# A graph network on one core: the weighted sums of the group in front move from the end of a turn to its middle

## The chip, the cores and the metric

The kernel runs on one core of a Trainium2 chip. The metric is the device time of one execution in microseconds. Three runs gave 2112.01, 2111.43 and 2106.19 us; the median is 2111.43 us.

## What is computed

The graph has 3125 nodes with 64 features and 103125 edges, sorted by target, each with 32 features. Two layers follow one another. The first is attention with two heads; cut to what matters:

```python
q, k, v = (h @ Wq + bq), (h @ Wk + bk), (h @ Wv + bv)   # per node, 2 heads of 64
e = edge_attr @ We
alpha = sum(q[tgt] * (k[src] + e), -1) / 8
ex = exp(alpha - segment_max(alpha, tgt)[tgt])
agg = segment_sum(ex / segment_sum(ex, tgt)[tgt] * (v[src] + e), tgt)
out = agg @ Wp + bp + x
x1 = layernorm(x + out + gelu(layernorm(out) @ W1 + b1) @ W2 + b2)
```

The second passes `relu([x1[src], x1[tgt], edge_attr] @ mW1 + mb1) @ mW2 + mb2` along each edge, sums it by target, and runs an update network and a layer norm on each node.

## The kernel before, in words

The edges are cut into 202 groups of 512 (`G`), four blocks `j` of 128 edges each. A group touches a window of 32 target nodes (`W`) that starts at `base`. Eight groups stand in a ring of buffers (`RING`, `z`, `idx`, `tgt`). The engines run the same list of groups, each in its own written order, tied by semaphores.

In the first layer a group g passes these steps:

- SyncE (SP) loads the source and target numbers and the edge features (`load_edges1`, L423 to L425). For the slot to be free it waits until group g - 8 has had its weighted sums (`s_agg`).
- GpSimd (POOL) fetches the source rows with four indirect transfers (`gather_group`, L455), one per block.
- TensorE (PE) turns the four blocks over (`transpose_rows`, L657), and ScalarE (ACT) copies them out of PSUM (`copy_rows`, L785, `zT`).
- PE makes the scores of the four blocks (`scores`, L667, two matmuls for each block in the trace). VectorE (DVE) masks them (`mask_scores`, L865, `SM`) and takes the maximum over the blocks (L873, `folded`).
- PE turns `folded` over (`turn_scores`, L674), DVE takes column maxima (L879), PE spreads them (`spread_maxima`, L679), and DVE forms the new maxima and the exponents (`new_maxima`, L891 to L901, `XE`).
- ACT takes the exponential (`weights`, L789, `E`).
- PE makes the weighted sums (`window_sums`, L689, eight matmuls in the trace), and DVE adds them to `acc` (`add_sums`, L910 and L915).

A turn of PE with number `off` spans three groups: it turns over the scores of group `off`, makes the scores of group `off + 1`, transposes the rows of group `off + 2` and takes the weighted sums of group `off - 1`. `window_sums` waits for the weights `E` of its group and for the sum of the group ahead of it to be in `acc`:

```python
pe.wait_ge(s_e, at(it, off) + 1)
if past(it, off, 1):
    pe.wait_ge(s_acc, at(it, off))
```

DVE's turn is: `mask_scores(off)`, `column_maxima(off)`, `add_sums(off - 2)`, `mark_others(off + 1)` (L857), `new_maxima(off)`. ACT's turn is `weights(off)`, then `copy_rows(off + 2)`.

Eight turns make one pass of a hardware loop (`later`). At its head each engine loads window bases into registers (`bases_of`; on PE one load for eight turns). A pass also carries the work of two tiles of 125 nodes, whose sums are complete (`nodes`). On PE this work stands behind a turn: `tile_turn` (L557) behind turn 0, `tile_first` (L565) behind turn 1, `tile_second` (L573) behind turn 3, `tile_turn_output` and `tile_heads` (L603, L488) behind turn 5, `tile_target` (L612) behind turn 6. `tile_first` waits for an ACT copy (L561), `tile_target` for two of them (L607, L608); ACT does these copies behind `copy_rows` of the same turn. DVE normalizes two tiles in turns 5 and 7.

The second layer has the same ring and its own turns. Its gathers begin when the last rows of the first layer are in memory.

Of the kernel before, what the change touches and what calls it, by code (L numbers as in the profile page):

```python
# [60 lines left out]
def slot(off):  # L61
    return off % RING
# [7 lines left out]
def at(it, off):  # L70
    return it * RING + off


def past(it, off, n):

    return not isinstance(it, int) or at(it, off) >= n


def build(nc, x, src, dst, ea, Wq, bq, Wk, bk, Wv, bv, We, Wp, bp, ln1_g, ln1_b, ln2_g, ln2_b, W1, b1, W2, b2,
          mW1, mb1, mW2, mb2, uW1, ub1, uW2, ub2, out):  # L80
    with ExitStack() as ctx:
# [566 lines left out]
        def first_edges_tensor(pe, r, first):  # L648
            def transpose_rows(it, off, js):
                s, g = slot(off), at(it, off)  # L650
                if 0 in js:
                    pe.wait_ge(s_gath1[s], gathered(r, it, off))
                    pe.wait_ge(s_ea1[s], 16 * (uses(it, off) + 1))
                    if past(it, off, 2):
                        pe.wait_ge(s_ztc, g - 1)
                for j in js:
                    last = nc.tensor.transpose(p_zt[0:P, off % 2, j * P:(j + 1) * P], z[:, s, j, :],  # L657
                                               ident[:, :])
                if J - 1 in js:
                    last.then_inc(s_zt, 1)  # L660

            def scores(it, off, js, base):

                if 0 in js:
                    pe.wait_ge(s_ztc, at(it, off) + 1)
                for j in js:
                    last = nc.tensor.matmul(p_s[:, :, 0, j, :], zT[0:ZF, off % 2, j * P:(j + 1) * P],  # L667
                                            queryT[0:ZF, :, bass.ds(base, W)], start=True, stop=True)
                if J - 1 in js:
                    last.then_inc(s_sc, 1)  # L670

            def turn_scores(it, off):
                pe.wait_ge(s_fold, at(it, off) + 1)
                nc.tensor.transpose(p_smt[:, 0:P], folded[:, off % 2, :], ident[:, :]).then_inc(s_smt, 1)  # L674

            def spread_maxima(it, off):

                pe.wait_ge(s_cm, at(it, off) + 1)
                nc.tensor.transpose(p_bc[:, 0:P], wide(colmax[:, off % 2:off % 2 + 1], [P, P]),  # L679
                                    ident[:, :]).then_inc(s_bc, 1)  # L680

            def window_sums(it, off):
# [4 lines that stand above are left out]
                e = E[:, off % 2, 0:HEADS * J * W].rearrange("p (h j n) -> p h j n", h=HEADS, j=J)  # L687
                for j in range(J):
                    last = nc.tensor.matmul(p_agg[0:ZF, 0:HW], z[:, slot(off), j, 0:ZF], e[:, :, j, :],  # L689
                                            start=(j == 0), stop=(j == J - 1))  # L690
                last.then_inc(s_agg, 1)

            def turn(it, off, base=None, rows=True):

                turn_scores(it, off)
                if base is not None:
                    scores(it, off + 1, [0], base)
                if rows:  # L700
                    transpose_rows(it, off + 2, [0])
                if base is not None:
                    scores(it, off + 1, [1], base)
                spread_maxima(it, off)
                if base is not None:
                    scores(it, off + 1, [2], base)
                if rows:
                    transpose_rows(it, off + 2, [1])
                if base is not None:
                    scores(it, off + 1, [3], base)  # L710
                if rows:
                    transpose_rows(it, off + 2, [2, 3])
                if past(it, off, 1):
                    window_sums(it, off - 1)

            def nodes(it, off, new, old):

# [23 lines left out]
            for off in range(RING):  # L741
                turn(0, off, b[off + 1])

            def later(it, old):
                b = bases_of(nc.tensor, base_i, at(it, 1), RING)
                for off in range(RING):
                    turn(it, off, b[off])
                    if first:
                        nodes(it, off, True, old)
# [8 lines left out]
            with nc.tensor.Fori(2 if first else 1, STEPS) as it:  # L758
                later(it, True)
            b = bases_of(nc.tensor, base_i, at(STEPS, 1), 1)  # L760
            turn(STEPS, 0, b[0], rows=False)
            if first:
                tile_turn(pe, LAST_T - 1)
# [793 lines left out]
```

## Time and profile before

| | |
|---|---|
| median of three runs | 2111.43 us |
| the profiled execution: its time, its span | 2112.66 us, 2110.8 us |
| PE busy | 1732.7 us, 82% |
| DVE busy | 1000.9 us, 47% |
| ACT busy | 430.7 us, 20% |
| POOL busy | 1540.7 us, 73% |
| mean granted clock of TensorE | 0.658 of full speed |
| first turn of the first layer, first gather of the second | 62.31 us, 1076.28 us |

Times in the rows are counted from the start of the span. In a timeline each row has the start and the duration in microseconds, the engine, the line, the operation with its tiles, the number of instructions merged, and in brackets the idle time of the engine ahead of it and what ended it. The start of a turn of PE is the start of its L674. A PE row that merges matmuls ends with the last one's end, and the next matmul starts before that end, as they are pipelined.

### The profile page before, as it was taken

What the parts mean: (1) busy time and instruction counts of PE and PEld (TensorE: products, weight loads), DVE (VectorE), ACT (ScalarE), POOL (GpSimd) and SP (SyncE); (2) the same over time, 40 slices, a digit from 0 to 9 for tenths busy, and PEclk for the clock granted to TensorE, in tenths of its full rate; (3) what the DMA queues carried; (4) which work ended last, traced back from release to release, by engine and by line L of the source; (5) the groups of instructions that cost most, each with busy time, mean ns of one, the idle gap of its engine ahead of it and who ended that gap; (6) DMA issues with size and microseconds to landing.
All of it is one profiled execution on the core that took longest, in us unless ns stands there. A gap on an engine that the chain in (4) does not pass through costs nothing.

```text
span 2110.8 us, 42174 instructions
## 1 busy us (share of the span) xinstructions
PE 1732.7 (82%) x10678; PEld 1570.2 (74%) x10679; DVE 1000.9 (47%) x4061; ACT 430.7 (20%) x861; POOL 1540.7 (73%) x1630
## 2 busy tenths in 40 slices
PE   5898888888888888888858888888878878888787
PEld 2797788788877887888747777777767767777676
DVE  5676667667667666666732222222222222223232
ACT  3322232232232232232211111111111111111110
POOL 5677777777777777777647777777777777777774
PEclk9997555555555555555557667766767777766775
DMA  3222222222222222222122222222222222222221
GB/s 74 39 43 43 43 41 43 42 42 43 43 43 42 43 42 42 43 43 41 35 39 44 45 43 45 43 44 45 45 43 45 44 45 46 43 43 46 43 46 21
DMA packets 410384, 91.14 MB, mean 43 GB/s; under 512 B 373500, under 2 KB 384385, under 8 KB 410342
## 3 DMA queue, kind: packets, MB, share of 16 engines
q0 software_dynamic: 51712, 53.06, 13.1%
q1 hardware_dynamic: 347816, 34.20, 12.0%
q10 hardware_dynamic: 10814, 3.41, 0.7%
q8 instruction: 15, 0.25, 0.0%
q14 instruction: 27, 0.22, 0.0%
HBM read 86.43 MB, written 4.04 MB: 43 GB/s over the span
## 4 chain that ended last, share of the span: by engine, by line
POOL 53%; issue 23%; PE 13%; DVE 6%; DMA 3%; DVEq 0%; POOLq 0%; SPq 0%; ACT 0%; ACTq 0%
POOL z L455 53%; PE banks L667 3%; PE banks L689 3%; PE banks L657 2%; DMA z<-source_rows,idx 2%; DMA tgt<-in_dst_dram 1%; PE banks L1506 1%; PE banks L674 1%; PE banks L679 1%; PE banks L488 1%; DVE folded L873 0%; DVE SM L865 0%; DVE tile_deviation L516 0%; DVE kept L910 0%; SPq L423 0%
## 5 line engine op out<-in xcount | busy, mean ns | idle before, releaser
L455 POOL DMA_INDIRECT z<-source_rows,idx x1616 | 1532.4, 948 | 544.9 <-issue 481.8
L1192 DVE COPY zT<-banks 128x512 f32<-128x512 f32 x202 | 139.8, 692 | 728.9 <-PE banks L1083 618.1
L667 PEld LDWEIGHTS banks<-queryT,zT 97*128 97x128 f32 x1616 | 425.8, 327 | 4.6 <-issue 3.4
L1083 PE MATMUL banks<-ident,z 128*128 128x128 f32 x808 | 263.3, 377 | 189.7 <-DMA z<-source_rows,idx 143.3
L667 PE MATMUL banks<-queryT,zT 97*128 x1616 | 416.2, 361 | 2.8 <-issue 2.8
L657 PE MATMUL banks<-ident,z 128*128 128x128 f32 x808 | 295.6, 418 | 74.0 <-DMA z<-source_rows,idx 70.7
L1083 PEld LDWEIGHTS banks<-ident,z 128*128 128x128 f32 x808 | 179.5, 242 | 215.5 <-issue 153.0
L1110 PEld LDWEIGHTS banks<-z,hid 128*128 128x128 f32 x1616 | 311.3, 268 | 20.7 <-ACT hid L1153 2.8
L1110 PE MATMUL banks<-z,hid 128*128 128x32 f32 x1616 | 324.6, 314 | 1.4 <-ACT hid L1153 0.3
L1092 PE MATMUL banks<-Wg,zT 128*128 128x128 f32 x1616 | 323.9, 363 | 0.0
L1153 ACT ACTIVATE hid<-banks 128x512 f32<-128x512 f32 x202 | 120.6, 597 | 898.7 <-PE banks L1092 867.8
L689 PEld LDWEIGHTS banks<-E,z 128*97 128x97 f32 x1616 | 287.1, 275 | 0.8 <-issue 0.8
L1092 PEld LDWEIGHTS banks<-Wg,zT 128*128 128x128 f32 x1616 | 283.8, 263 | 0.0
L689 PE MATMUL banks<-E,z 128*97 128x64 f32 x1616 | 283.0, 352 | 0.1
L657 PEld LDWEIGHTS banks<-ident,z 128*128 128x128 f32 x808 | 197.9, 274 | 93.6 <-DMA z<-source_rows,idx 82.4
L789 ACT ACTIVATE E<-XE 128x320 f32<-128x320 f32 x202 | 94.9, 470 | 709.5 <-DVE XE L896 692.0
L879 DVE TENSOR_REDUCE colmax<-banks 128x1 f32<-128x128 f32 x202 | 58.7, 291 | 171.3 <-PE banks L674 171.0
L674 PE MATMUL banks<-ident,folded 128*128 128x128 f32 x202 | 85.9, 425 | 60.3 <-issue 48.1
L873 DVE TENSOR_REDUCE folded<-SM 128x64 f32<-128x256 f32 x202 | 120.6, 597 | 6.9
L785 ACT COPY zT<-banks 97x512 f32<-97x512 f32 x202 | 114.6, 567 | 11.8 <-PE banks L657 11.8
L1102 PEld LDWEIGHTS banks<-z,ones 128*1 128x1 f32 x1616 | 69.7, 94 | 51.5 <-issue 50.1
L674 PEld LDWEIGHTS banks<-ident,folded 128*128 128x128 f32 x202 | 49.8, 247 | 73.4 <-issue 57.9
(174 smaller groups left out, 1543.1 us busy)
## 6 DMA issues: line engine op xcount, KB each, us to landing
z<-in_edge_attr_dram SPq DMA_DIRECT2D x404, 64.0 KB, 2.3
z<-source_rows,idx POOLq DMA_INDIRECT x1616, 2.4
idx<-in_src_dram SPq DMA_DIRECT2D x404, 2.0 KB
tgt<-in_dst_dram SPq DMA_DIRECT2D x404, 2.0 KB
Wg<-target_rows SPq DMA_DIRECT2D x202, 16.0 KB
target_rows<-tile_targets ACTq DMA_DIRECT2D x25, 62.5 KB
source_rows<-X ACTq DMA_DIRECT2D x24, 31.2 KB
out_dram<-tile_out ACTq DMA_DIRECT2D x24, 31.2 KB
```

What stands on the lines that cost most here:

```text
L455: nc.gpsimd.indirect_dma_start(z[:, s, j, 0:D], None, table[:, :], bass.IndirectOffsetOnAxis(ap=idx[:, s, j:j + 1].bitcast(U32), axis=0)). ...
L657: last = nc.tensor.transpose(p_zt[0:P, off % 2, j * P:(j + 1) * P], z[:, s, j, :], ident[:, :])
L667: last = nc.tensor.matmul(p_s[:, :, 0, j, :], zT[0:ZF, off % 2, j * P:(j + 1) * P], queryT[0:ZF, :, bass.ds(base, W)], start=True, stop=True)
L674: nc.tensor.transpose(p_smt[:, 0:P], folded[:, off % 2, :], ident[:, :]).then_inc(s_smt, 1)
L689: last = nc.tensor.matmul(p_agg[0:ZF, 0:HW], z[:, slot(off), j, 0:ZF], e[:, :, j, :], start=(j == 0), stop=(j == J - 1))
L785: nc.scalar.copy(zT[0:ZF, off % 2, :], p_zt[0:ZF, off % 2, :]).then_inc(s_ztc, 1)
L873: nc.vector.tensor_reduce(folded[:, off % 2, 0:HW].rearrange("p (h n) -> p h n", h=HEADS), SM[:, off % 2, :, :, :].rearrange("p h j n -> p ...
L1083: last = nc.tensor.transpose(p_zt[:, off % 2, j * P:(j + 1) * P], z[:, s, j, :], ident[:, :])
L1092: last = nc.tensor.matmul(p_pre[:, off % 2, j * HID:(j + 1) * HID], zT[:, off % 2, j * P:(j + 1) * P], Wg[:, slot(off), :], start=True, st ...
L1110: last = nc.tensor.matmul(p_sum[:, off % 2, 0:W], hid[:, off % 2, j, :], z[:, slot(off), j, D + ED:P], start=(j == 0), stop=(j == J - 1))
L1153: nc.scalar.activation(hid[:, off % 2, :, :].rearrange("p j n -> p (j n)"), p_pre[:, off % 2, :], ACT.Relu).then_inc(s_hid, 1)
L1192: nc.vector.tensor_copy(zT[:, off % 2, :], p_zt[:, off % 2, :]).then_inc(s_ztc2, 1)
```

## The change

In `turn` of the first layer on PE, `window_sums(it, off - 1)` moves from the end of the turn to its middle: behind the scores of the third block, and ahead of the transpositions of blocks 1, 2 and 3 and of the scores of the last block. No instruction is added or taken away.

```diff
                 spread_maxima(it, off)
                 if base is not None:
                     scores(it, off + 1, [2], base)
+                if past(it, off, 1):
+                    window_sums(it, off - 1)
                 if rows:
                     transpose_rows(it, off + 2, [1])
                 if base is not None:
                     scores(it, off + 1, [3], base)
                 if rows:
                     transpose_rows(it, off + 2, [2, 3])
-                if past(it, off, 1):
-                    window_sums(it, off - 1)
```

## Rows read from the trace of the kernel before

**Rows 1.** The page's fifth part: the gathers of both layers.
```profile
L455 POOL DMA_INDIRECT z<-source_rows,idx x1616 | 1532.4, 948 | 544.9 <-issue 481.8
```

**Rows 2.** Busy time by stretch: steady first layer, second layer.
```profile
core 0: us, PE busy (x) PEld busy (x) DVE busy (x) ACT busy (x) POOL busy (x), PEclk, DMA share, GB/s
171.01:1052.00 880.99, 749.32 (x4137) 711.54 (x4137) 599.58 (x2464) 249.16 (x528) 662.43 (x698) 0.54 0.25 42
1076.00:2110.80 1034.80, 837.15 (x5856) 735.76 (x5856) 279.91 (x1158) 124.94 (x227) 764.65 (x808) 0.70 0.26 43
```

**Rows 3.** Waits of PE in the first layer: total us, times, longest.
```profile
PE banks L657 <- DMA z<-source_rows,idx: 70.7, 93, 1.9
```

**Rows 4.** Timeline of a turn near the start of the layer, and two later starts.
```profile
65.16 0.41 DVE L865 SCALAR_TENSOR_TENSOR SM<-other,banks 128x256 f32<-128x256 f32 x1
...
65.61 0.59 DVE L873 TENSOR_REDUCE folded<-SM 128x64 f32<-128x256 f32 x1
...
66.26 0.47 PE L674 MATMUL banks<-ident,folded 128*128 128x128 f32 x1 [0.83 <-DVE folded L873]
...
68.12 0.53 PE L667 MATMUL banks<-queryT,zT 97*128 x2
...
68.87 1.46 PE L689 MATMUL banks<-E,z 128*97 128x64 f32 x8
69.15 0.57 ACT L785 COPY zT<-banks 97x512 f32<-97x512 f32 x1
...
70.12 0.42 PE L674 MATMUL banks<-ident,folded 128*128 128x128 f32 x1
...
73.93 0.42 PE L674 MATMUL banks<-ident,folded 128*128 128x128 f32 x1
```

**Rows 5.** Timeline: the mask of the first group, for which DVE waited.
```profile
59.62 1.49 PE L667 MATMUL banks<-queryT,zT 97*128 x6
...
61.21 0.42 DVE L865 SCALAR_TENSOR_TENSOR SM<-other,banks 128x256 f32<-128x256 f32 x1 [3.99 <-PE banks L667]
```

**Rows 6.** Timeline of PE: starts of turns 8, 16, 21 to 24 and 200.
```profile
95.00 0.47 PE L674 MATMUL banks<-ident,folded 128*128 128x128 f32 x1 [1.57 <-issue]
...
133.06 0.47 PE L674 MATMUL banks<-ident,folded 128*128 128x128 f32 x1 [2.15 <-issue]
...
153.77 0.42 PE L674 MATMUL banks<-ident,folded 128*128 128x128 f32 x1
...
159.46 0.47 PE L674 MATMUL banks<-ident,folded 128*128 128x128 f32 x1
164.83 0.42 PE L674 MATMUL banks<-ident,folded 128*128 128x128 f32 x1
171.01 0.47 PE L674 MATMUL banks<-ident,folded 128*128 128x128 f32 x1 [2.17 <-issue]
...
1052.00 0.47 PE L674 MATMUL banks<-ident,folded 128*128 128x128 f32 x1 [0.46 <-DVE folded L873]
```

**Rows 7.** Timeline: the end of a turn 1 with `tile_first`.
```profile
498.63 0.57 ACT L785 COPY zT<-banks 97x512 f32<-97x512 f32 x1
...
499.09 0.26 ACT L561 COPY tile_columns<-banks 65x125 f32<-65x125 f32 x1
...
499.73 0.68 PE L565 MATMUL banks<-tile_columns,W1N 65*64 65x125 f32 x2
...
500.35 0.48 PE L674 MATMUL banks<-ident,folded 128*128 128x128 f32 x1
```

**Rows 8.** Timeline: the end of a turn 6 with `tile_target`.
```profile
483.97 0.57 ACT L785 COPY zT<-banks 97x512 f32<-97x512 f32 x1
...
484.90 0.79 PE L612 MATMUL banks<-mWB,tile_columns 65*125 65x128 f32 x2 [0.31 <-ACT nodesT L608]
...
485.49 0.42 PE L674 MATMUL banks<-ident,folded 128*128 128x128 f32 x1
```

**Rows 9.** Busy time of PE and granted clock in two stretches.
```profile
core 0: us, PE busy (x), PEclk, DMA share, GB/s
...
640.00:650.00 10.00, 9.38 (x49) 0.50 0.26 43
...
660.00:670.00 10.00, 6.23 (x44) 0.83 0.23 40
```

## The prediction, on record before the result was known

> **What bounds the kernel now.** I read the page's costliest groups first, then busy time by stretch, then PE's waits, then the timeline turn by turn. The reader is to see who is short of time in each layer, and by how little.
>
> The page has 1616 gathers on POOL of 948 ns, with 481.8 us of "issue" between them, 0.30 us for each [rows 1]. So one gather costs 0.948 + 0.300 = 1.248 us, one group of four 4.99 us, and a pass of eight turns 39.9 us. The gathers of both layers take 1616 x 1.248 = 2017 us of the span of 2110.8. The stretches agree: the steady first layer has 698 gathers, 698 x 1.248 = 871 us of 881, the second 808, 1008 us of 1035 [rows 2]. POOL sets the pace in both.
>
> PE follows closely: 749.3 of 881 us busy [rows 2]. What it has to spare shows as the wait of the first transposition of a turn for gathered rows, 70.7 us in 93 waits [rows 3]. The second view of this is a turn that waits for no data. Near the start of the layer the ring is full, and there turns start at 66.26, 70.12 and 73.93 [rows 4]: 3.86 us, the restart behind a wait included, and then 3.81. The starts of turns 16 and 24 lie 37.95 us apart, with one short wait in them [rows 6]; this is what PE, DVE and ACT need for a pass, node tiles included. So PE has 39.9 - 38.0 = 2.0 us to spare in eight turns, 0.25 us a turn. What the change costs up to that is free; what is above it is paid 23 times.
>
> **The change part by part.** Nothing is added. Eight matmuls move, and their 1.25 us of issue (68.87 to 70.12, [rows 4]) now stand ahead of the last scores, where they stood behind them.
>
> *The loop that is touched.* The last scores of group `off + 1` release the mask, then the fold, then `turn_scores` of the next turn. Before, three things stood on PE between the last scores and `turn_scores`: two transpositions and the window sums. They hid mask and fold. Now only two transpositions do.
>
> *A plain turn.* Counted from its start, the last scores start at 68.12 - 66.26 = 1.86 [rows 4]. With the sums ahead, 1.86 + 1.25 = 3.11. They end 0.53 later, at 3.64. The mask starts 0.10 after the end of the scores for which it waited (59.62 + 1.49 = 61.11, against 61.21, [rows 5]). From the mask's start to `turn_scores` is 66.26 - 65.16 = 1.10 us, and there PE was waiting for just this [rows 4]. The turn takes 3.64 + 0.10 + 1.10 = 4.84 us. PE's own work ends its issue at (68.87 - 66.26) + 1.25 = 3.86 as before, so it idles 0.98 us (4.84 less 3.86), less what node work fills. This is 0.15 under POOL's 4.99: plain turns alone would stay hidden.
>
> *The two waits of the moved sums.* Weights of group `off - 1` are made in the turn ahead (their exponential starts some 2.5 us into it), so that wait is free. The other, for `acc`, ends when DVE has added group `off - 2`, directly behind the column maxima on DVE. The spreading on PE waits for those maxima too, and with a block's scores it stands ahead of the sums; together they take about as long as the two additions. I cost this wait at nothing; at worst it is 0.1 us in turns 5 and 7.
>
> *The rows' copy.* ACT's copy starts 0.28 after PE's issue has passed the last transposition (68.87, 69.15, [rows 4]). Now that is at 3.86 + 0.28 = 4.14, where it was at 2.89. It ends at 4.71. The scores that need it start 0.26 after the next turn's start, 5.10. Free in a plain turn. But behind this copy on ACT stand the copies of the node tiles, and PE waits for them ahead of `turn_scores`:
> - Turn 1, `tile_first`: L561 starts 0.46 after the rows' copy and takes 0.26 [rows 7], so it ends at 4.86. PE starts L565 some 0.05 later, and `turn_scores` comes 0.62 after that (499.73, 500.35, [rows 7]): the turn takes 5.53.
> - Turn 6, `tile_target`: from the rows' copy to L612 is 0.93, from there to `turn_scores` 0.59 [rows 8]: 4.14 + 0.93 + 0.59 = 5.66.
>
> *Turns where DVE leads.* In turn 5 DVE normalizes a tile; it goes from 153.77 to 159.46, 5.69 us [rows 6]. The moved sums end well inside: spreading at about 1.46, last scores done at about 4.0, while the mask starts at 4.6 anyway. Unchanged. In turn 7 the same, and behind it PE stands 2.17 us for its register load: 164.83 to 171.01, 6.18 us [rows 6]. The load starts while PE still works, and the work ahead of it is as long as before; I take 6.18, with 0.4 more as the upper bound, if the load starts that much later for the instructions now queued behind the `acc` wait.
>
> *The other node work* (`tile_turn`, `tile_second`, `tile_turn_output`, `tile_heads`) lies in the new idle time of turns 0, 3 and 5: free.
>
> *A pass.* Four plain turns (0, 2, 3, 4) 19.36, turn 1 5.53, turn 5 5.69, turn 6 5.66, turn 7 6.18: 42.42 us. That is 2.5 above POOL's 39.9. POOL is no longer the bound of this layer; the loop through PE's last scores, DVE and `turn_scores` is.
>
> *The sum.* Turns 16 to 200 take 1052.00 - 133.06 = 918.9 us now [rows 6]. They would take 23 x 42.42 = 975.7, less 1.1 because the last pass loads one base only: 974.6, 55.7 more. In the turns ahead of these PE lives on the full ring. Turns 1 to 6 go from 3.81 to 4.84, 6 x 1.03 = 6.2. In turns 8 to 15 (38.06 us, [rows 6]) six are not led by DVE; they would lose between 0 and 6.2, and I take 4, as some carry node work already. At the end turn 200 has no transpositions behind its scores: 0.9 more. Together 6.2 + 4 + 55.7 + 0.9 = 66.8 us. The second layer starts when the first is done and keeps its order, so all of it reaches the end.
>
> *The clock.* The granted clock is 0.54 in the steady first layer [rows 2]: (0.54 - 0.50) / 0.50 = 8% of it at 2.4 GHz, the rest at 1.2. The spells come seldom, after dense work such as 9.38 of 10 us (0.50), a stretch later 6.23 of 10 (0.83) [rows 9]; today they buy nothing, as POOL leads. My durations are those of 1.2 GHz. With an idle time of 0.8 to 1 us in every plain turn, PE is never that dense, and I expect the spells to become fewer: nearly the full 66.8. I take off 3: +64, so 2176 us by the median. The Trainium skill ("TensorE: Matmul & The Clock Gate", Part 1, the HAM clock gate) has the low clock as the default, which activity releases and idleness brings back. By it the change would rather lose the fast spells, and the sum would be the full 2178; by the row's 8% carried over unchanged it would be the 2158 of the second rival.
>
> The profiled execution took 2112.66 us for a span of 2110.8; it is 1.2 above the median. Span after: about 2175.
>
> **The rivals.**
>
> *Hidden behind POOL: no change.* Place: the same loop. If mask and fold were answered sooner, or PE took the last scores sooner than the rows say, a pass would stay under 39.9 us and POOL would go on setting the pace. Six turns (0 to 4 and 6) carry the loss, so it decides at 2.5 / 6 = 0.4 us per turn, a plain turn of 4.4 in place of 4.84. For it: a plain turn by itself is under 4.99. Against it: each term of 4.84 is a measured row. Time 2111. The other way round, a gain: the sums release the ring's slot sooner, but POOL waited for loads in the first layer only for some 6 us near its start, so at the very most 2105; nothing else in POOL's stream can shrink.
>
> *The fast clock helps.* If 8% of the layer or more runs at 2.4 GHz, a plain turn there takes 3.64 / 2 + 1.20 = 3.02, 1.8 less, and a pass some 10 less. 8% of that over 24 passes is 19 us: 2158. Fast throughout would bring a pass under POOL's pace, and the time to 2111.
>
> *More is late.* The register load at the loop's head starts 0.4 later (23 x 0.4 = 9 us), and each of six turns waits 0.1 more, for slower answers between engines (14 us): 2199.
>
> **How the numbers follow.** The forecast 0.62, the fast clock 0.17, more is late 0.12, hidden 0.07, faster 0.02. The range takes the forecast with an error of 0.15 us in each of six turns (21 us either way), the clock's rival and the later load: 2140 to 2205. A measurement here can tell 0.3%, 6 us, from no change. Slower by more than that: 0.91; within it 0.07; faster 0.02.
>
> **What would show it.** After: L674 starts in plain turns 4.84 apart, with PE idle ahead of L674 until `folded`, in most turns; the wait of L657 for gathered rows gone from the steady layer, or nearly; DVE waiting for L667 ahead of its mask, which it did once before; POOL with new idle time of some 60 us in the first layer, ended by target numbers; the second layer's first gather near 1140 us and its length, 1035 us, as before. I am wrong if passes still take 40 us, if L657 still waits for rows, or if the clock in this layer rises above 0.6.

## The result

The changed kernel takes 2199.3 us (2195.5 to 2200.0, four runs), the kernel before in the same comparison 2108.8 us (2105.9 to 2112.0, four runs). The ratio is 1.0422, with a 95% interval of 1.041 to 1.0435: slower by 90 us. The span of the profiled execution went from 2110.8 to 2198.2 us, 87.4 more. The forecast was 2176, with a range of 2140 to 2205: the time lies 23 us above the forecast and 6 us under the upper end.

### The profile page after: what moved, and what is told of

It is laid out like the page before. It is cut to its first block, busy times and chain, and to the rows that moved or that the text cites. A ratio compares the mean times of both kernels' runs of the same rounds, so it can differ in the third digit from the quotient of the medians.

```text
span 2198.2 us, 42174 instructions
## 1 busy us (share of the span) xinstructions
PE 1791.0 (81%) x10678; PEld 1587.4 (72%) x10679; DVE 1012.7 (46%) x4061; ACT 452.0 (21%) x861; POOL 1542.8 (70%) x1630
## 4 chain that ended last, share of the span: by engine, by line
POOL 34%; PE 32%; issue 17%; DVE 14%; DVEq 1%; ACT 1%; DMA 0%; ACTq 0%; POOLq 0%; SPq 0%
POOL z L455 34%; PE banks L667 10%; PE banks L689 9%; PE banks L657 4%; DVE folded L873 4%; PE banks L674 4%; DVE SM L865 3%; PE banks L679 2%; DVE tile_deviation L516 1%; PE banks L1506 1%; PE banks L612 1%; DVE tile_deviation L514 1%; PE banks L565 1%; DVEq L387 1%; DVE kept L910 0%
## 5 line engine op out<-in xcount | busy, mean ns | idle before, releaser
L455 POOL DMA_INDIRECT z<-source_rows,idx x1616 | 1534.5, 950 | 629.4 <-issue 484.7
L667 PE MATMUL banks<-queryT,zT 97*128 x1616 | 437.2, 375 | 2.8 <-issue 2.8
L667 PEld LDWEIGHTS banks<-queryT,zT 97*128 97x128 f32 x1616 | 433.0, 332 | 4.2 <-issue 3.4
L1083 PEld LDWEIGHTS banks<-ident,z 128*128 128x128 f32 x808 | 178.8, 241 | 214.3 <-issue 144.9
L689 PE MATMUL banks<-E,z 128*97 128x64 f32 x1616 | 305.9, 369 | 0.1
L657 PEld LDWEIGHTS banks<-ident,z 128*128 128x128 f32 x808 | 212.8, 293 | 2.6 <-issue 2.6
L674 PE MATMUL banks<-ident,folded 128*128 128x128 f32 x202 | 94.6, 468 | 128.2 <-DVE folded L873 80.1
L674 PEld LDWEIGHTS banks<-ident,folded 128*128 128x128 f32 x202 | 37.8, 187 | 187.3 <-DVE folded L873 122.4
L865 DVE SCALAR_TENSOR_TENSOR SM<-other,banks 128x256 f32<-128x256 f32 x202 | 84.9, 420 | 161.8 <-PE banks L667 161.3
```

Source lines behind the costliest of these rows:

```text
L455: nc.gpsimd.indirect_dma_start(z[:, s, j, 0:D], None, table[:, :], bass.IndirectOffsetOnAxis(ap=idx[:, s, j:j + 1].bitcast(U32), axis=0)). ...
L865: nc.vector.scalar_tensor_tensor(out=SM[:, off % 2, :, :, :].rearrange("p h j n -> p h (j n)"), in0=wide(other[:, off % 2, :, :].rearrange ...
L1083: last = nc.tensor.transpose(p_zt[:, off % 2, j * P:(j + 1) * P], z[:, s, j, :], ident[:, :])
```

## The profile after

The costliest groups first, the rows of the page's fifth part that answer to [rows 1] and to the loop of the prediction. Columns: busy us and mean ns, idle time ahead and what ended it.

```profile
L455 POOL DMA_INDIRECT z<-source_rows,idx x1616 | 1534.5, 950 | 629.4 <-issue 484.7
...
L657 PE MATMUL banks<-ident,z 128*128 128x128 f32 x808 | 297.4, 421 | 2.3 <-issue 2.3
...
L674 PE MATMUL banks<-ident,folded 128*128 128x128 f32 x202 | 94.6, 468 | 128.2 <-DVE folded L873 80.1
...
L865 DVE SCALAR_TENSOR_TENSOR SM<-other,banks 128x256 f32<-128x256 f32 x202 | 84.9, 420 | 161.8 <-PE banks L667 161.3
```

The gathers cost the same, and POOL stands idle for 84.5 us more (629.4 against 544.9, [rows 1]). PE's transpositions no longer wait for rows: 2.3 us of idle time where [rows 3] had 70.7. The waits now lie in the loop from the scores to `turn_scores`: DVE waits 161 us for the scores ahead of its mask, PE 80 us for the fold.

Busy time by stretch, turns 24 to 200 and the second layer:

```profile
core 0: us, PE busy (x) PEld busy (x) DVE busy (x) ACT busy (x) POOL busy (x), PEclk, DMA share, GB/s
187.92:1137.49 949.57, 800.02 (x4136) 727.33 (x4136) 610.25 (x2464) 268.09 (x528) 654.52 (x688) 1.00 0.23 39
1167.00:2198.20 1031.20, 839.28 (x5856) 738.78 (x5856) 278.87 (x1155) 124.93 (x227) 761.35 (x805) 0.72 0.26 43
```

The same turns took 1052.00 - 171.01 = 881.0 us before [rows 2, 6] and take 949.6. The second layer did not change: its first gather comes at 1162.32 us (forecast near 1140), and from there it takes 1035.9 us, before 1034.5. The clock column needs care: 1.00 in the first layer is not a fast clock. The column follows recorded changes of the clock, and here the first one comes only in the second layer; until then it reads 1.00. The kernel before also reads 1.00 from 60 to 176 us, with slow matmuls. The durations decide. `turn_scores` takes 0.47 us behind a wait, as turn 200 did before, at a recorded 0.50 [rows 6]. In a spell at the fast clock it takes 0.33, as the filled kernel below shows. In the changed kernel no `turn_scores` takes less than 0.42: its first layer runs at the slow level throughout. So the sign "the clock in this layer rises above 0.6" is met by the column and not by the clock.

The starts of one pass of eight turns, PE's timeline (start, duration, idle time ahead in brackets):

```profile
576.99 0.47 PE L674 MATMUL banks<-ident,folded 128*128 128x128 f32 x1 [2.05 <-issue]
...
582.01 0.48 PE L674 MATMUL banks<-ident,folded 128*128 128x128 f32 x1 [0.58 <-DVE folded L873]
...
587.65 0.48 PE L674 MATMUL banks<-ident,folded 128*128 128x128 f32 x1
...
592.57 0.47 PE L674 MATMUL banks<-ident,folded 128*128 128x128 f32 x1 [0.79 <-DVE folded L873]
...
597.55 0.48 PE L674 MATMUL banks<-ident,folded 128*128 128x128 f32 x1 [0.47 <-DVE folded L873]
...
602.54 0.47 PE L674 MATMUL banks<-ident,folded 128*128 128x128 f32 x1 [0.79 <-DVE folded L873]
...
608.22 0.47 PE L674 MATMUL banks<-ident,folded 128*128 128x128 f32 x1 [0.20 <-DVE folded L873]
...
614.08 0.42 PE L674 MATMUL banks<-ident,folded 128*128 128x128 f32 x1
...
620.23 0.47 PE L674 MATMUL banks<-ident,folded 128*128 128x128 f32 x1 [2.08 <-issue]
```

The differences are 5.02, 5.64, 4.92, 4.98, 4.99, 5.68, 5.86 and 6.15, together 43.2 us; before, a pass took 918.9 / 23 = 39.95 [rows 6]. Inside a plain turn, the timeline of all engines from 592.57 on:

```profile
594.29 1.51 PE L689 MATMUL banks<-E,z 128*97 128x64 f32 x8
...
595.60 0.42 PE L657 MATMUL banks<-ident,z 128*128 128x128 f32 x1
...
595.82 0.53 PE L667 MATMUL banks<-queryT,zT 97*128 x2
...
596.45 0.42 DVE L865 SCALAR_TENSOR_TENSOR SM<-other,banks 128x256 f32<-128x256 f32 x1 [1.19 <-PE banks L667]
...
596.90 0.59 DVE L873 TENSOR_REDUCE folded<-SM 128x64 f32<-128x256 f32 x1
```

The last scores end at 595.82 + 0.53 = 596.35, the mask starts 0.10 later, and 1.10 us from there `turn_scores` starts, at 597.55. This is [rows 4] with the last scores 1.39 us later, 3.25 us into the turn and not 1.86.

## The experiments

Each was compared with the kernel before on the same chip; that ran at 2107.5 to 2115.7 us.

**1. Is POOL out of the way? One gather in four left out.** In the first layer the fourth block of a group is not fetched from group 8 on; it keeps the rows of an earlier group. The same edit was made to both kernels.

```diff
-            for j in range(J):
+            for j in range(J if s_gath is s_gath2 or (isinstance(it, int) and it == 0) else J - 1):
                 nc.gpsimd.indirect_dma_start(
```

The counts for which PE waits were fitted to it. The changed kernel:

> The changed kernel without the fourth gather of each group from group 8 on in the first layer (its block keeps the rows of an earlier group, so the sums of the first layer are of other data). POOL's work there falls by a quarter, 242 us. Theory: POOL no longer sets the pace of this layer, so 2199 as with four (some us less where PE shares memory with transfers). Rival, POOL still does: far below 2190.

Measured: 2197.7 us, ratio 1.0416 (1.0394 to 1.0438). A quarter of POOL's work of this layer is worth nothing. The kernel before:

> The kernel before, without the fourth gather of each group from group 8 on in the first layer. Theory: here POOL does set the pace, and with it out of the way PE's own pass of 37.95 us shows, 2.0 less than 39.95, over 23 passes: 2063 us. That is also the pass from which the changed kernel's 43.2 is to be counted. Rival, PE and POOL are bound together and nothing moves: 2109.

Measured: 2052.8 us, ratio 0.9733 (0.9717 to 0.9749), 57 us faster. One pass, its start and that of the next (L674 is L679 in this file):

```profile
508.59 0.47 PE L679 MATMUL banks<-ident,folded 128*128 128x128 f32 x1 [2.06 <-issue]
...
546.10 0.47 PE L679 MATMUL banks<-ident,folded 128*128 128x128 f32 x1 [2.08 <-issue]
```

A pass takes 37.5 us, 2.4 less than with four gathers; the forecast said 37.95. So the kernel before was bound by POOL, with PE close behind, and the changed one is not bound by POOL. All of this is at the slow clock: in the profiled execution without the fourth gather, no `turn_scores` of the kernel before takes less than 0.42 us either, though PE was busy for 92% of turns 24 to 200.

```profile
core 0: us, PE busy (x), PEclk, DMA share, GB/s
170.78:994.93 824.15, 762.16 (x4136) 1.00 0.22 38
```

The move cost the loop 43.2 - 37.5 = 5.7 us a pass. POOL's pace hid 2.4 of them, and 3.3 were paid.

**2. Which part? The sums one step later.**

```diff
-                if past(it, off, 1):
-                    window_sums(it, off - 1)
                 if rows:
                     transpose_rows(it, off + 2, [1])
                 if base is not None:
                     scores(it, off + 1, [3], base)
+                if past(it, off, 1):
+                    window_sums(it, off - 1)
                 if rows:
                     transpose_rows(it, off + 2, [2, 3])
```

> The sums stand one step later than in the changed kernel: behind the last scores, ahead of the last two transpositions. If the loss has two parts, the hidden mask and fold and the late copy of the rows, this gives back the first and keeps the second: turn_scores comes in time (3.86 us), but the first scores wait for the rows' copy until 4.85, so a plain turn takes about 4.6 in place of 4.92, turns 1 and 6 stay at 5.64 and 5.86: a pass of 41.7, time about 2155 us. Rival, all of the loss is mask and fold: 2109. Rival, all of it is the copy: 2199 as the changed kernel.

Measured: 2152.7 us, ratio 1.0215 (1.0191 to 1.0238). Here mask and fold are hidden again, and what is left are ACT's late copies, of the rows and of the node tiles behind them. PE and ACT in one of its turns:

```profile
74.94 0.42 PE L674 MATMUL banks<-ident,folded 128*128 128x128 f32 x1
...
75.19 0.59 ACT L785 COPY zT<-banks 97x512 f32<-97x512 f32 x1 [1.18 <-PE banks L657]
...
75.91 0.68 PE L667 MATMUL banks<-queryT,zT 97*128 x2 [0.54 <-ACT zT L785]
```

`turn_scores` comes in time, but the scores behind it stand 0.54 us for the copy. Plain turns early in the layer took 4.77, not 4.6. PE's waits for ACT from 171 to 1090 us:

```profile
PE banks L667 <- ACT zT L785: 35.9, 88, 0.5
PE banks L612 <- ACT nodesT L608: 23.5, 22, 1.1
PE banks L565 <- ACT tile_columns L561: 18.3, 22, 0.8
```

About half of the loss is mask and fold, the other half ACT's copies: the move takes the cover from both.

**3. The copies of the node tiles.** In turns 1 and 6, ACT does them ahead of its weights and of the rows' copy.

```diff
                 for off in range(RING):
+                    if first and off in (1, 6):
+                        nodes(it, off, True, True)
                     turn(it, off)
-                    if first:
+                    if first and off not in (1, 6):
                         nodes(it, off, True, True)
```

> The changed kernel, but in turns 1 and 6 of passes 2 to 24 ACT does the copies of the node tiles ahead of its weights and its copy of the rows. Theory: tile_first and tile_target no longer wait for ACT, turn 1 goes from 5.64 to about 4.95 and turn 6 from 5.86 to about 5.0: 1.5 us a pass, 23 passes, 35 us back: 2164 us. Rival, these waits lie under the wait for the fold anyway: 2199.

Measured: 2181.7 us, ratio 1.0348 (1.0325 to 1.0372): 18 us back, half of what I expected. Turns 1 and 6 did go to 4.98 and 4.99. But turn 7 went from 6.15 to 6.83. Its timeline:

```profile
606.95 0.48 PE L674 MATMUL banks<-ident,folded 128*128 128x128 f32 x1 [0.37 <-DVE folded L875]
...
608.08 0.28 DVE L881 TENSOR_REDUCE colmax<-banks 128x1 f32<-128x128 f32 x1
...
613.78 0.47 PE L674 MATMUL banks<-ident,folded 128*128 128x128 f32 x1 [2.30 <-issue]
```

The column maxima come 1.13 us after `turn_scores` (0.45 in the changed kernel), because DVE has a tile's variance ahead of them. Counted from the start of turn 6 they come at 6.12 (601.96, 608.08), in the changed kernel at 6.31 (608.22, 614.53): `turn_scores` of turn 7 starts 0.87 us sooner, DVE's answer only 0.19. So turns 6 and 7 together gave back 0.19. Turn 2 also grew, from 4.92 to 5.17; its cause is open.

**4. Both edits together.** The order of experiment 2 and the copies of experiment 3.

> The sums behind the last scores, ahead of the last two transpositions, and ACT's copies of node tiles first in turns 1 and 6. Theory: plain turns 4.6, turns 1 and 6 4.6 to 5.0, turn 5 5.7, turn 7 6.15: a pass of about 39.8, level with the gathers: 2109 to 2125. Rival, the order by itself still costs: 2150 or more.

Measured: 2123.4 us, ratio 1.0051 (1.0034 to 1.0068), a pass of 40.1. This is not because both covers are whole again. PE no longer waits for the copies of the node tiles, but it waits for the rows' copy as in experiment 2 (171 to 1060 us):

```profile
PE banks L667 <- ACT zT L785: 35.9, 88, 0.5
```

The loop of this kernel takes 40.1 us a pass, 2.6 more than the 37.5 of the kernel before with POOL out of the way. POOL's pace of 39.95 would hide nearly all of that. So the expected number came true, level with the gathers, with a loop that is itself slower than before.

**5. The fold twice.**

```diff
+                nc.vector.tensor_reduce(kept[:, :, :], SM[:, off % 2, :, :, :].rearrange("p h j n -> p h n j"),
+                                        AX.X, ALU.max)
                 nc.vector.tensor_reduce(folded[:, off % 2, 0:HW].rearrange("p (h n) -> p h n", h=HEADS),
```

> The changed kernel with DVE's fold done twice, the first time into a scratch tile: 0.6 us more between last scores and turn_scores. Theory: plain turns 4.95 to 5.55, turn 5 0.6 longer, turn 1 hardly (it waits for ACT until 5.64), turns 6 and 7 0 to 0.5 longer: some 3.5 us a pass and 0.6 in each of the 12 first turns, +85 us: 2285. Rival, the fold is not on the path: 2199.

Measured: 2254.4 us, ratio 1.0694 (1.0673 to 1.0715), 55 us above the changed kernel. Plain turns went from 4.92 to 5.41: the second fold costs 0.50 us and not 0.63, as it starts 0.51 after the first, before the first one's end. The fold is on the path; I had priced it too high.

**6. The wait for the addition.** The sums get two PSUM banks in turn, so the wait is for an addition one group earlier. To make room, the turned scores and the spread maxima share one bank here, where they had one each. The wait, cut from the edit:

```diff
-                if past(it, off, 1):
-                    pe.wait_ge(s_acc, at(it, off))
+                if past(it, off, 2):
+                    pe.wait_ge(s_acc, at(it, off) - 1)
```

> The order of the changed kernel, but the sums have two PSUM banks in turn, so they no longer wait for the addition of the group ahead of it. My theory, in which this wait is hidden by the spreading and a block of scores: no change, 2199 +- 3 us. Rival, the moved sums stand waiting for the addition: 2190 or less, 0.1 us or more back in each turn.

Measured: 2187.3 us, ratio 1.0373 (1.035 to 1.0396), 12 us back. That is the rival's time, but not its place. Plain turns stayed as they were (5.03, 5.64, 4.92, 4.99, 4.99); the wait costs them nothing. Turn 7 alone fell, from 6.15 to 5.76 (L674 is L675 here):

```profile
609.41 0.42 PE L675 MATMUL banks<-ident,folded 128*128 128x128 f32 x1
...
615.17 0.47 PE L675 MATMUL banks<-ident,folded 128*128 128x128 f32 x1 [1.68 <-DVE folded L874]
```

PE's register load at the loop's head starts while matmuls ahead of it still run. It starts 1.5 us after the start of turn 7 here (609.41, 610.9), and 1.8 in the changed kernel (614.08, 615.9). That the wait for the addition, in front of it in PE's queue, had held it is the likely reading, but argued from the edit: the edit also moved a bank, and in the changed kernel the addition had begun at 614.99, 0.9 us ahead of the load. The size was the 0.4 us that the prediction had kept as a bound, at another place than it was meant for.

**7. The idle time of PE filled.** Four transpositions of a constant into unused PSUM behind the last ones of each turn, 0.85 us at the slow clock, in the time in which PE waits anyway.

```diff
                 if rows:
                     transpose_rows(it, off + 2, [2, 3])
+                for _ in range(4):
+                    nc.tensor.transpose(banks[:, 3, 256:384], ident[:, :], ident[:, :])
```

> The changed kernel with four more transpositions of a constant behind the last ones of each turn, 0.85 us of PE work of no use in the idle time ahead of turn_scores (about 0.98 us in a plain turn). Theory: hidden in plain turns, 0.1 to 0.6 us more where node work stands there too or where the register load follows (turn 7: up to 0.85): some 1 us a pass, 2199 to 2225. Rival, density brings the fast clock back and this matters: below 2190, with shorter matmuls in the first layer.

Measured: 2120.4 us, ratio 1.0043 (1.0027 to 1.006). More work, and 79 us faster than the changed kernel. The same order with the same semaphore waits costs 9 us in place of 90. The steady first layer by the clock:

```profile
171.00:1058.00 887.00, 717.93 (x4840) 650.69 (x4840) 605.09 (x2464) 261.77 (x527) 668.69 (x698) 0.77 0.26 42
```

A granted clock of 0.77 is 54% of the time at 2.4 GHz. In a spell:

```profile
461.76 0.33 PE L674 MATMUL banks<-ident,folded 128*128 128x128 f32 x1
...
463.44 0.87 PE L689 MATMUL banks<-E,z 128*97 128x64 f32 x8
...
465.80 0.33 PE L674 MATMUL banks<-ident,folded 128*128 128x128 f32 x1 [0.55 <-DVE folded L875]
...
466.72 0.33 PE L657 MATMUL banks<-ident,z 128*128 128x128 f32 x1 [0.30 <-DMA z<-source_rows,idx]
...
469.68 0.33 PE L674 MATMUL banks<-ident,folded 128*128 128x128 f32 x1 [0.38 <-DVE folded L875]
...
471.90 0.33 PE L657 MATMUL banks<-ident,z 128*128 128x128 f32 x1 [1.61 <-DMA z<-source_rows,idx]
```

The sums take 0.87 us, not 1.51. PE still waits for the fold, but it also waits for gathered rows again: POOL sets the pace. Early in the layer, with the ring full, plain turns in such spells take 3.56.

**8 and 9. Two and three of them.**

> The changed kernel with two transpositions of a constant (0.43 us) in the idle time ahead of turn_scores, where four took it from 2199 to 2120 us. If the clock is what four of them brought, and it follows PE's density step by step, two give back a part: some fast spells in the first layer, 2150 to 2190. Rival, the spells need the gap nearly full: 2199 to 2203, no change of the clock recorded in the first layer.

> The same with three (0.64 us): spells in a third to a half of the first layer, 2120 to 2150, between two and four of them. Rival: as two if both are below what the clock asks, 2200.

Measured: two 2198.0 us (2167.9 to 2201.1 over six runs), ratio 1.0387 (1.0356 to 1.0418); three 2129.6 us (2121.9 to 2150.2 over eight), ratio 1.0092 (1.0053 to 1.0132). The granted clock from 200 to 1000 us:

```profile
200.00:1000.00 800.00, 718.36 (x3909) 0.57 0.25 41
```

```profile
200.00:1000.00 800.00, 665.05 (x4231) 0.71 0.26 42
```

The first is two, the second three; four show 0.77. The profiled execution of two is its fastest, 2168 us, with some spells; the other five took 2189.8 or more. So time and clock go together, and near the edge one kernel's executions differ by 33 us. My 2150 to 2190 for two missed the median.

**10 and 11. The same in the kernel before.** One and three such transpositions ahead of the sums.

> The kernel before with one more transposition of a constant (0.21 us of PE) ahead of the sums of each turn. If PE has 2.0 us to spare in a pass, this takes 1.7 of it and costs nothing but 0.2 us in each of the first 16 turns: 2109 to 2114. Rival, PE sets the pace already: 0.21 x 200 = +42, 2151.

> The kernel before with three more such transpositions (0.64 us) in each turn. With 2.0 us to spare a pass: the six turns that PE leads grow by 3.8 us, turn 7 by up to 0.6: 41.8 to 42.4 a pass, 1.9 to 2.5 over the gathers' 39.9, 23 passes, and some 8 us in the first turns: 2160 to 2175. Rival, PE has 0.6 us a turn to spare: 2115 or less.

Measured: one 2118.4 us, ratio 1.0032 (1.0019 to 1.0045), a little above my 2109 to 2114; three 2119.8 us, ratio 1.0041 (1.0026 to 1.0055), where I expected 2160 to 2175. Read as a test of spare time, three would say that PE has 0.64 us to spare in each turn. But its clock from 200 to 1000 us is 0.69, against 0.54 in the kernel before [rows 2]: the added work brought the fast level with it.

```profile
200.00:1000.00 800.00, 653.83 (x4208) 0.69 0.27 42
```

So this experiment doesn't measure what it was made for. Experiment 1 does, as it adds nothing to PE.

Near the start of the layer the kernel before has no wait of PE to fill; its turns there take 3.81 us at the slow clock [rows 4]. With three transpositions more they fall to 3.12 (from 73.78 to 76.90). And the kernel before without the fourth gather (experiment 1), which hardly waits, stayed slow. So the added transpositions bring the fast clock whether they fill a gap or not, and having few gaps does not bring it by itself.

No version that does all of the work beats the kernel before, whose first layer runs at POOL's pace already.

## Why the prediction was right, and where its sizes were off

- *POOL bounds the kernel before, PE has 2.0 us a pass to spare.* Right in kind; the pass is 37.5 us when POOL is out of the way, so 2.4.
- *The moved sums take the cover from mask and fold.* Shown: the waits of DVE for L667 and of PE for `folded`, experiment 2, and experiment 5. With POOL out of the way in both kernels, and both at the slow clock, a pass takes 43.3 against 37.5 us.
- *A plain turn of 4.84 us.* This term was too small: 4.92 to 5.02. Of 4.98 in the turn shown, mask and fold are 0.10 and 1.10 as forecast, the scores 0.53. The last scores start at 3.25 (592.57, 595.82) and not at 3.11. The sums issue in 1.31 (594.29, 595.60) where [rows 4] gave 1.25. The other 0.08 comes at the turn's restart: in turn 3 the next transposition comes 0.39 after the first scores, in turn 2, which `tile_first` leads, 0.32. It is not the wait alone, as behind a wait near the layer's start it is 0.32 too (71.44, 71.76), and turns 1 to 5 take 4.91 or 4.92 us; the cause is open.
- *Turn 1 5.53, turn 6 5.66, for ACT's copies.* Measured 5.64 and 5.86, the mechanism as told: the copy starts at 4.24 and not 4.14, for the same later issue. Experiment 3 shows that undoing them gives back only half.
- *Turns 5 and 7, 5.69 and 6.18.* Measured 5.68 and 6.15.
- *The copy of the rows is free in a plain turn.* True only behind the wait for the fold, which covers it. Experiment 2 takes that away, and near the layer's start the copy alone holds a plain turn at 4.77, against 4.92 with mask and fold in the open.
- *The wait for the addition costs nothing.* Right for plain turns. In turn 7 nothing was lost against the forecast (6.15 against 6.18), but with this wait one group earlier the turn is 0.4 us shorter.
- *The sum.* Turns 16 to 200 now take 992.9 us (from 144.57 to 1137.49), 74.0 more; I had 55.7. The difference, 18.3, is 0.8 us in each of 23 passes, from the terms above. The turns ahead of them lost 11.5 (forecast 10.2), turn 200 1.2 (0.9). That makes 86.7 of the 87.4.
- *The clock.* I took off 3 us for spells that stay; there are none left. So the outcome was right, but the reason that I gave, that PE is no longer dense enough, is not borne out. The kernel before without the fourth gather was busy for 762 of 824 us and experiment 4 for 797 of 881, and neither profiled execution has a fast `turn_scores` in the first layer; the kernel before, busy for 749 of 881, had 8% of fast clock. The rule cited from the Trainium skill ("TensorE: Matmul & The Clock Gate", Part 1), activity releases the fast clock and idleness ends it, fits the changed kernel (8% of the steady layer before, nothing after) and the filled one (54%), and does not fit these two. What I had not seen either is how much the fast level can give here. I listed the clock as 19 us at most for today's share of spells, and wrote that the layer fast throughout would be back at 2111; with four transpositions added it got to 2120. This does not make the clock a cause of the loss: the 5.7 us a pass are there with both kernels slow.

The rivals: hidden behind POOL is ruled out by experiment 1. The fast clock helps was wrong for this kernel and right as a mechanism. More is late came nearest to the time, with 2199, in good part by luck. The 0.1 to 0.2 us in each of six turns was there, but not from slower answers between engines: mask and fold took their 0.10 and 1.10, and PE's own issue was longer. The 9 us for a later register load were not lost, as turn 7 took 6.15 with 6.18 forecast.

Open: what brings the fast clock. The kernel before has turns without a wait near its start (3.81 us apart, [rows 4]) and is slow in them, and the filled kernel was fast there, as was the kernel before with transpositions added. No run here separates the number of matmuls from their kind.

## What to carry to other kernels

When an instruction moves inside a loop of several engines, find what its old place covered: here it stood between a producer on PE and two consumers, mask and fold on DVE and the copy on ACT, and hid both answers. Compare the new loop with the pace of whatever bounds the kernel now, turn by turn, since turns led by another engine neither lose nor give back. An experiment that adds work to PE can bring the fast clock and so hide the cost that it was to show; one that takes work from the engine that sets the pace does not have this flaw. And a change that costs nothing may still have made a loop slower, up to the pace of another engine.

## What the runs showed of the hardware that was not expected

- 0.85 us of useless matmuls a turn in a wait of PE made the changed kernel 79 us faster (2199 to 2120), with the granted clock of the steady first layer at 0.77.
- PE busy for 762 of 824 us did not bring the fast clock: in the profiled execution of the kernel before without the fourth gather, every `turn_scores` of the first layer took 0.42 to 0.48 us. With three transpositions added to each turn of the kernel before, the clock from 200 to 1000 us was 0.69.
- The recorded clock reads 1.00 until its first change. Durations must be looked at beside it: 0.47 us for a `turn_scores` behind a wait at the slow level, 0.33 at the fast one.
- PE's load of eight bases into registers takes 1.93 us, and it starts while matmuls ahead of it are still running. With the wait for the addition moved one group earlier (experiment 6) it started 0.3 us sooner, and the turn was 0.4 us shorter.
- Two folds in a row cost 0.50 us more than one, though each is shown with 0.57 to 0.59.
